# Four graph layers in one kernel: node sums of layers 3 and 4 in a loop of their own, factors ahead of the barrier, 32-column products and whole 128-row blocks

## The edit

In layers 3 and 4 the node sums leave the projection loop. TensorE arrives at the barrier, does eight of them, transposes the factors' row, does the other fourteen and only then waits for the barrier. The factors are computed between arrival and wait, and ScalarE loads the exponential's table ahead of them. Layer 3's projection is scaled by ScalarE, tile by tile behind each node sum, instead of by VectorE at once. Layer 4's head products have 32 columns of weights, as the divisors' have, so there are twice as many. The first sweep's transposes and mask products always take whole blocks of 128 rows; the surplus rows are not used.

```diff
             def node_sum(q):
...
-                return PE.matmul(bank(4)[:, 0:D], ones[0:kp(t), :], rhs, start=q == 0, stop=q == T - 1)
+                PE.matmul(bank(4)[:, 0:D], ones[0:kp(t), :], rhs, start=q == 0, stop=q == T - 1).then_inc(sum_ps, 1)
...
                 product(t)
-                if i and t >= 2:
-                    node_sum(t - 2)
             if i:
-                node_sum(T - 2)
-                node_sum(T - 1).then_inc(sum_ps, 1)
+                arrive(pe, "pe")
+                for q in range(ROWS_FROM):
+                    node_sum(q)
+                pe.wait_ge(fg_ok, i)
+                k, heads = (None, ("r2", H2), ("r3", H3))[i]
+                pe_rows(k, smalls[:, 6, 0:heads * T], heads)
+                for q in range(ROWS_FROM, T):
+                    node_sum(q)
+                all_here(pe, "pe")
...
-                for r, nr in enumerate(rows_in(c)):
-                    ins = PE.transpose(psT[n % 2][0:kp(t), r * R:r * R + nr],
-                                       ablk[0:nr, ld.buf, r, (t % 4) * R:(t % 4) * R + kp(t)], ident[0:nr, 0:nr])
+                for r in range(tiles_in(c)):
+                    ins = PE.transpose(psT[n % 2][0:kp(t), r * R:(r + 1) * R],
+                                       ablk[:, ld.buf, r, (t % 4) * R:(t % 4) * R + kp(t)], ident)
...
-                    for r, nr in enumerate(rows_in(c)):
-                        ins = PE.matmul(bank(be)[0:nr, r * 21:(r + 1) * 21].rearrange("p (s h) -> p s h", s=3)[:, :, 0:wide_u],
-                                        m[0:k, n % 2, r * R:r * R + nr], ub[0:k, t, :, lo:lo + wide_u],
+                    for r in range(tiles_in(c)):
+                        ins = PE.matmul(bank(be)[:, r * 21:(r + 1) * 21].rearrange("p (s h) -> p s h", s=3)[:, :, 0:wide_u],
+                                        m[0:k, n % 2, r * R:(r + 1) * R], ub[0:k, t, :, lo:lo + wide_u],
...
             for n in range(UNITS):
                 c, t = divmod(n, T)
                 b0 = 3 * (c % 2)
+                if c == 0:
+                    pe.wait_ge(l2_scaled, t + 1)
+                if n == T:
+                    pe.wait_ge(sum_ok, 1)
...
-                        for g in range(2):
-                            PE.matmul(bank(h + v)[g * C3:(g + 1) * C3, 0:w], proj3[0:kp(t), t, (h + g) * C3:(h + g + 1) * C3],
-                                      PM3[0:kp(t), n % 3, h + g, v * BANK:v * BANK + w], start=False, stop=t == T - 1, skip_group_check=True)
+                        for q in range(P // DQ):
+                            PE.matmul(bank(h + v)[q * DQ:(q + 1) * DQ, 0:w], proj3[0:kp(t), t, h * C3 + q * DQ:h * C3 + (q + 1) * DQ],
+                                      PM3[0:kp(t), n % 3, h + q * DQ // C3, v * BANK:v * BANK + w], start=False, stop=t == T - 1,
+                                      skip_group_check=True)
...
             if i:
-                act.wait_ge(sum_ps, i)
-                S.copy(sum_bc, bank(4)[:, 0:D]).then_inc(sum_ok, 1)
+                arrive(act, "act")
+                S.activation(mrow[:, 0:1], ones[:, 0:1], ACT.Exp)
...
             factors(0, H2)
             act_rows(act, "r2", H2)
+            all_here(act, "act")
+            for t in range(T):
+                act.wait_ge(sum_ps, t + 1)
+                for h in range(H2):
+                    x = proj2[0:kp(t), t, h, 0:C2]
+                    ins = S.activation(x, x, ACT.Copy, scale=smalls[0:kp(t), 5, h * T + t:h * T + t + 1])
+                ins.then_inc(l2_scaled, 1)
+            sums_copied(act, 1)
...
-            stage_end(act, "act")
             factors(1, H3)
             act_rows(act, "r3", H3)
+            all_here(act, "act")
...
             above(0)
+            sums_copied(act, 2)
             scaled_tile(0)
...
-            stage_end(dve, "dve")
+            arrive(dve, "dve")
             factors(0, H2, score2[:, :, 0:H2], score2[:, :, H2:])
+            all_here(dve, "dve")
             g2 = smalls[:, 5, 0:H2 * T].rearrange("p (h t) -> p t h", h=H2)
-            dve.wait_ge(sum_ok, 1)
             for nr, ts in FULL:
-                V.tensor_copy(proj2[0:nr, ts, :, C2:], g2[0:nr, ts].unsqueeze(3))
-                x = proj2[0:nr, ts, :, 0:C2]
-                ins = V.tensor_tensor(x, x, g2[0:nr, ts].unsqueeze(3).to_broadcast([nr, ts.stop - ts.start, H2, C2]), ALU.mult)
-            ins.then_inc(l2_scaled, 1)
+                ins = V.tensor_copy(proj2[0:nr, ts, :, C2:], g2[0:nr, ts].unsqueeze(3))
+            link(ins)
```

More of the change, by code:

```diff
@@ L48 @@
 LN3 = LN1 + CH
+ROWS_FROM = 8
 MASKS_AHEAD = 4
@@ L804, in maxima @@
                 G.partition_all_reduce(cmax[:, 0:heads], cpart[:, 0:heads], P, RMAX).then_inc(cm_ok, 1)
-            stage_end(pool, "pool")
+            arrive(pool, "pool")
             maxima(0, H2)
+            all_here(pool, "pool")
             def positive_added(k):
@@ L1113, in _ @@
             pe_project(pe, 1, wcat2, D + 2 * H2, lambda: [product_h1(t) for t in range(FIRST_TILE[CH - 1], T)])
[L1114 to L1117, removed]
             for n in range(UNITS):
@@ L1135, in _ @@
             pe_project(pe, 2, wcat3, D + 2 * H3)
-            stage_end(pe, "pe")
-            pe.wait_ge(fg_ok, 2)
-            pe_rows("r3", smalls[:, 6, 0:H3 * T], H3)
             def backs(v):
@@ L1166, in _ @@
                         pe.wait_ge(l3_g, 1)
+                        pe.wait_ge(sum_ok, 2)
                     for v, w in halves:
@@ L1194, in act_project, with sums_copied @@
             if i:
-                act.wait_ge(sum_ps, i)
-                S.copy(sum_bc, bank(4)[:, 0:D]).then_inc(sum_ok, 1)
+                arrive(act, "act")
+                S.activation(mrow[:, 0:1], ones[:, 0:1], ACT.Exp)
+        def sums_copied(act, i):
+            act.wait_ge(sum_ps, i * T)
+            S.copy(sum_bc, bank(4)[:, 0:D]).then_inc(sum_ok, 1)
         def act_rows(act, k, heads):
@@ L1947, in _ @@
             dve_project(dve, 1, ((proj2[:, :, :, 0:C2], 0, 0, D), (score2, 0, D, D + 2 * H2)), {4: last_normed})
-            stage_end(dve, "dve")
+            arrive(dve, "dve")
             factors(0, H2, score2[:, :, 0:H2], score2[:, :, H2:])
+            all_here(dve, "dve")
             g2 = smalls[:, 5, 0:H2 * T].rearrange("p (h t) -> p t h", h=H2)
-            dve.wait_ge(sum_ok, 1)
             for nr, ts in FULL:
-                V.tensor_copy(proj2[0:nr, ts, :, C2:], g2[0:nr, ts].unsqueeze(3))
-                x = proj2[0:nr, ts, :, 0:C2]
-                ins = V.tensor_tensor(x, x, g2[0:nr, ts].unsqueeze(3).to_broadcast([nr, ts.stop - ts.start, H2, C2]), ALU.mult)
-            ins.then_inc(l2_scaled, 1)
+                ins = V.tensor_copy(proj2[0:nr, ts, :, C2:], g2[0:nr, ts].unsqueeze(3))
+            link(ins)
             def sums_out(c):
                 dve.wait_ge(l2_mm, (c + 1) * T)
+                if c == 0:
+                    dve.wait_ge(sum_ok, 1)
                 if c:
```

## The computation

```python
# layer 1: three signed attention heads and two gated cells
node_support = node_adj_norm @ h          # the first sweep; also the +/- masks times h @ W
# layer 3 (2 heads), and layer 4 (4 heads, softmax over axis 0):
xt = jnp.einsum('nf,hfo->hno', x, W)      # projection
scores = leaky_relu(e1[:, :, None] + e2[:, None, :], 0.2)
scores = jnp.where(adj > 0, scores, NEG_INF)          # layer 4: adj > 0.5
attn = softmax(scores, axis=-1)
h_prime = jnp.einsum('hij,hjo->hio', attn, xt)
```

## The kernel as it stood

| what | before |
|---|---|
| median of three runs | 2214.51 us (2214.03 to 2216.03) |
| profiled execution, its time and span | 2215.14 us, 2213.4 us |
| TensorE, VectorE, ScalarE busy | 94%, 70%, 43% |
| share of the chain that ended last: TensorE, VectorE, ScalarE | 68%, 20%, 7% |
| layer 3: last copy of the projection, first masked weights | begin at 1534.10 and 1547.16 us |
| VectorE's scaling of layer 3's projection (L1955) in between | 5.75 us |
| layer 4: last copy of the projection, first masked weights | begin at 1822.04 and 1837.58 us |
| layer 4's projection: longest waits of L859 for ScalarE's copy | 3.94 and 2.87 us |
| layer 4, 2040 to 2060 us: TensorE and VectorE busy | 20.00 and 19.76 us |

### Profiler output for the unedited kernel

The page is one execution under the profiler, slowest core; times in us unless marked ns, Lnnn a source line. Parts: engine busy times, 40 slices in busy tenths (PEclk is TensorE's granted clock), DMA queues, the critical chain, the costliest instruction groups (busy, mean ns, idle before and its releaser), DMA issues.

```text
span 2213.4 us, 26319 instructions
## 1 busy us (share of the span) xinstructions
PE 2091.2 (94%) x9738; PEld 1155.1 (52%) x9747; DVE 1555.6 (70%) x2623; ACT 949.8 (43%) x1459; POOL 129.8 (6%) x169
## 2 busy tenths in 40 slices
PE   7999998899999998999999999997999977999996
PEld 4556665344444455555555444555999952222232
DVE  4655546797978876444778844344899947879997
ACT  3222215788888877664222310001021237534342
POOL 0000000000000000000001110000010130002011
PEclk9999999899999999999999999999999988999997
DMA  7665634455555555642000044441000116323231
GB/s 231 223 208 182 222 107 184 171 173 195 195 184 182 204 168 164 221 141 83 0 1 0 0 124 129 130 130 38 29 20 20 39 41 206 88 86 83 72 89 36
DMA packets 133168, 265.56 MB, mean 120 GB/s; under 512 B 15259, under 2 KB 62905, under 8 KB 130201
## 3 DMA queue, kind: packets, MB, share of 16 engines
q1 hardware_dynamic: 114712, 234.50, 33.5%
q10 hardware_dynamic: 18324, 29.34, 3.5%
HBM read 220.43 MB, written 43.36 MB: 119 GB/s over the span
## 4 chain that ended last, share of the span: by engine, by line
PE 68%; DVE 20%; ACT 7%; issue 3%; DMA 1%; POOL 0%; DVEq 0%; SPq 0%; ACTq 0%; POOLq 0%
PE banks L1044 19%; PE banks L1095 9%; PE banks L947 9%; PE banks L1160 8%; PE banks L1129 6%; PE banks L1171 4%; PE banks L936 3%; DVE arena L2025 3%; DVE arena L2097 2%; DVE arena L1669 2%; ACT arena L1276 2%; PE banks L859 2%; PE banks L988 1%; PE banks L956 1%; DVE arena L1752 1%
## 5 line engine op out<-in xcount | busy, mean ns | idle before, releaser
L1044 PE MATMUL banks<-arena 128*128 128x512 f32 (+2 forms) x1512 | 586.3, 546 | 20.0 <-DVE arena L1752 19.8
L1044 PEld LDWEIGHTS banks<-arena 128*128 128x128 f32 x1512 | 284.2, 190 | 312.7 <-issue 232.6
L2097 DVE SCALAR_TENSOR_TENSOR arena<-arena 128x1024 f32<-128x1024 f32 (+3 forms) x264 | 293.6, 1181 | 33.0 <-PE banks L1171 25.7
L1752 DVE TENSOR_TENSOR arena<-arena 128x1536 f32<-128x1536 f32 (+4 forms) x132 | 201.9, 1530 | 156.0 <-ACT arena L1312 148.4
L1160 PE MATMUL banks<-arena 128*64 128x512 f32 (+3 forms) x1056 | 222.6, 561 | 13.0 <-DVE arena L2097 12.9
L1129 PE MATMUL banks<-arena 128*124 128x129 f32 (+2 forms) x1936 | 219.5, 275 | 10.5 <-DVE arena L2025 10.4
L947 PE MATMUL banks<-arena 128*128 128x512 f32 (+4 forms) x528 | 224.6, 547 | 0.2 <-ACT arena L1217 0.2
L1129 PEld LDWEIGHTS banks<-arena 128*124 128x124 f32 (+2 forms) x1936 | 216.5, 187 | 13.5 <-issue 7.3
L1095 PE MATMUL banks<-arena 128*128 128x512 f32 (+4 forms) x528 | 207.6, 547 | 4.9 <-DVE arena L1854 3.7
L1669 DVE CUSTOM_DVE_ANT_0 arena<-arena 128x2708 f32<-128x2708 bf16 (+1 forms) x66 | 196.2, 2973 | 2.2 <-DMA arena<-e_rows 1.9
L1305 ACT ACTIVATE arena<-arena 128x512 f32<-128x512 f32 (+4 forms) x264 | 162.7, 662 | 81.3 <-PE banks L1044 74.5
(11 more groups left out here) (223 smaller groups left out, 2227.9 us busy)
## 6 DMA issues: line engine op xcount, KB each, us to landing
arena<-hw_rows SPq DMA_DIRECT2D x126, 384.0 KB, 3.2
arena<-adj_T SPq DMA_DIRECT2D x126, 256.0 KB, 3.2
arena<-in_adj SPq DMA_DIRECT2D x17, 1354.0 KB
arena<-in_adj SPq DMA_DIRECT2D x42, 512.0 KB
adj_T<-arena ACTq DMA_DIRECT2D x63, 256.0 KB, 2.2
arena<-adj_T SPq DMA_DIRECT2D x84, 192.0 KB, 2.8
arena<-in_adj SPq DMA_DIRECT2D x15, 1024.0 KB
arena<-in_adj SPq DMA_DIRECT2D x15, 768.0 KB
```

What stands on the lines that cost most here:

```text
L1044: ins = PE.matmul(bank(2 * (c % 2) + f)[:, 0:wid(c)], hs[0:R, m % 3, h * D + f * P:h * D + (f + 1) * P], E[0:R, n % 3, h, 0:wid(c)], start ...
L1752: V.tensor_tensor(e, e, a, ALU.mult).then_inc(s["p_ok"], 1)
L2097: V.scalar_tensor_tensor(PM3[0:k, n % 3, h, 0:w], r3_bc[0:k, h, c * WW:c * WW + w], smalls[0:k, 4, h * T + t:h * T + t + 1], mask3[0:k, n ...
```

## Measured

New time over old: 0.982, so faster.

The changed kernel takes 2174.85 us (median of four runs, 2172.61 to 2176.66) against 2214.27 before: ratio 0.982, 95% interval 0.9803 to 0.9837, a gain of 1.8% that is clear of the spread. The profiled execution took 2175.57 us with a span of 2173.9.

The account below looks back on a forecast made before the run. TensorE was taken to set the pace wherever the change touches. Savings of 13 (first sweep), 10.5 (layer 3's hand-over), 8 (layer 4's) and 10 us (layer 4's sweep) sum to 41.5, giving 2173 us, range 2163 to 2186.

Parts of the forecast that it names:

- Whole blocks: First sweep's last group: with whole blocks a unit falls from 2.65 to about 2.04 us, saving 13 us.
- 32-column head products: Layer 4's sweep: one shape saves 7 us in the first third; behind it VectorE keeps most, 3 us more.
- Layer 3's hand-over: Twenty node sums (8.6 us) leave the TensorE-filled loop, the table load (1.28 us) the chain: about 10.5 us gained.
- Layer 4's hand-over: Node sums leave the loop; ScalarE stalls hide some, first mask waits behind sum copy: about 8 us gained.
- The way to slower: Layer 4's doubled 32-column products bound by issue: 3.4 us more per wide unit, 2333 us; chance of slower 0.03.

## Looking back

### Why the prediction was right, and where it was wrong

The kernel went from 2214.27 to 2174.85 us, and 2173 had been forecast, within 2163 to 2186. Two of its four terms were right in mechanism and about right in size, one was too small by 4.0 us, and one was wrong by 9.0. That the sum missed by only 2 us is partly luck: the 4.0 us, and 2.9 us in two stretches for which nothing was forecast, made up for most of the 9.0.

The main cause of the gain is that TensorE no longer changes the shape of its operands within a unit. It gives about 24 of the 39.5 us: 12.6 in the first sweep and 11.1 in layer 4's. Layer 3's node sums, out of its projection loop, give another 7.8.

- **Whole blocks, 13 us forecast, 12.6 measured.** The step was that a unit with a 20-row block took 2.65 us because of changes of shape, and would take 2.04. It takes 2.04. With the blocks cut again but the cut mask products put side by side, four changes in a unit instead of six, the same instructions took 2.47 us and the kernel 2184.1 (one run). What is left to 2.04 also stands at the changes: a cut mask product starts 0.10 us behind a whole one, two cut ones 0.034 us apart, whole ones 0.025. In five more traces of kernels that are the same here, the first sweep ended 10.7 to 12.4 us sooner than before.
- **32-column head products, 10 us forecast with 7 in the first third; 14.0 measured in the sweep, 8.6 in the first third, 5.1 in the second.** The step that a unit falls from 5.44 to 5.12 us was right (5.16). With 64 columns put back alone the unit took 5.45 us again and the kernel 2189.8; with 64 columns and four changes in a unit instead of two it took 5.73 us and the kernel 2205.1, though the products were the same. The step that failed in size is that VectorE, busy for 19.76 of 20 us in one window, would keep most of the gain behind the first third: the second third of the sweep fell from 130.9 to 125.9 us, as much as the 32 columns gave in the first. Over this whole third VectorE had been idle for 10.6 us before, so the window did not stand for it. Up to the last divisor product the sweep takes 352.1 us before, 349.3 with 64 columns put back and 338.2 with 32. The first 2.8 us are not the columns: the first third was 3.5 us longer before with the same instructions, in its first unit and in its 20-row tile, where the granted clock was lower (0.50 against 0.96 for the tile's divisor products, 3.64 us against 1.93), and the last third 0.7 us shorter.
- **Layer 3's hand-over, 10.5 us forecast, 11.0 measured.** The step was that TensorE fills the projection loop, so each sum that leaves it is 0.43 us off the path. A tile fell from 1.53 to 1.10 us. With layer 3's sums put back alone, the loop was 7.8 us longer and the kernel took 2187.5 us. The other 3.2 us came behind the loop, from its last copy to the first masked weights, which fell from 13.1 to 9.9 us; 1.28 and the barrier had been forecast for it. No run separates what did this: the table load, the barrier, or the scaling given to ScalarE. In three other traces of kernels that are the same here the loop ran at a mean granted clock of 0.95 and took 1.7 us more, so the 11.0 is at the upper end of 9.0 to 11.0. Not foreseen: the sums keep TensorE busy up to the sweep, whose first 6 us then run at a granted clock of 1.00 instead of 0.66 before, and the sweep is 1.8 us shorter.
- **Layer 4's hand-over, 8 us forecast, 1.0 lost.** The step was that most of the sums' 0.43 us apiece would come off here too, and that the sum copy ahead of the first mask would cost little. Three things took it. First, this loop waits for ScalarE and VectorE (7.7 us of TensorE's waits for ScalarE before, 7.5 after; for VectorE 1.3 and 5.0), and with less work in it TensorE's granted clock fell from 0.86 to 0.78: from its first transposes to the last copy it went from 49.2 to 46.8 us only. Secondly, GpSimd's reduction over partitions started about 6 us behind its last addition, 6.45 us before and 6.44 after; before, VectorE's maxima came late, behind the barrier, and waited 1.5 us for it, after they waited 3.5. With GpSimd's last six additions of the bias left out, the reduction began 0.1 us behind the maxima and the hand-over took 13.9 us instead of 18.9. Thirdly, ScalarE waited 4.09 us for the last fourteen sums, which a lower clock of 0.79 had stretched from 6.4 to 8.1 us. With layer 4's sums back in the loop alone, loop and hand-over took 62.1 us together instead of 65.7 (63.1 to 65.7 in five kernels with the sums behind the loop). The kernel took 2174.8 us, and without the six additions 2173.9: neither gain shows in the total. In the traces what runs ahead of this stretch differs by up to 5 us between kernels that are alike there, which is more than the gain.
- **The way to slower did not come.** It would have been 32-column products bound by issue. Four passes of 32 columns of weights, with four weight loads, take 0.43 us together, as the divisor products had done before.

On the gap ahead of GpSimd's reduction, the Trainium skill, page GPSIMD Engine Reference, section Instruction dispatch, says that the first call of a freshly loaded kernel pays a load of about 6 us that the profile does not show as an instruction. The traces have a gap of that size, 6.1 to 6.5 us in seven kernels; that it is such a load is not shown by any run here.

### What to carry to other kernels

Where TensorE sets the pace, compare the start-to-start time of a unit with its columns at full rate: what is left over at each change of operand shape goes away when all products of a unit have one shape, even if some then do useless rows or there are twice as many. Take work out of a loop only where the engine fills it; in a loop that waits for others the same work is nearly free (22 sums of 0.43 us each made layer 4's loop 1.2 us longer), and outside it may hold up what comes next. Three microseconds of hand-over are best read from the stretch itself, as the total varies by more.

### What was not expected of the hardware

- A change between 64-column and 32-column products cost about 0.14 us each (units of 5.16, 5.45 and 5.73 us with none, two and four of them), and one between whole and 20-column mask products 0.09 us.
- GpSimd's reduction over partitions began 6.1 to 6.5 us behind its last elementwise addition, even when its input had been ready for 3 us, and 0.1 to 0.2 us behind its input when the addition lay further back.
- An idle time of 3.4 us in TensorE was followed by sums at a mean granted clock of 0.79; without that idle time (0.1 us) the same fourteen ran at 1.00, 6.40 us instead of 8.09.
